# The last attention stage in rounds of eight heads

**Profiler page.** How to read it: one execution, slowest core, us unless ns; L and a number is a source line. 1 busy time by engine, 2 the same in 40 slices (tenths; PEclk the granted TensorE clock), 3 DMA queues, 4 the chain that set the end, 5 groups by cost and what they waited for, 6 DMA issues and landing times.

```text
span 259.0 us, 5552 instructions; the slowest of 8 cores (254.0 to 259.0 us)
## 1 busy us (share of the span) xinstructions
PE 240.5 (93%) x2002; PEld 195.2 (75%) x2002; DVE 151.0 (58%) x351; ACT 142.3 (55%) x484; POOL 128.4 (50%) x143
## 2 busy tenths in 40 slices
PE   4979989999999989988999999999979998899994
PEld 2847867888888868856888888887759886677773
DVE  3516587555648975525555555542563248899863
ACT  1356656466666632557655566552335447776760
POOL 2087735758667773108422552441633976773000
PEclk9968999999999999999999999999988999999999
DMA  4969997243230003000100000000000000000000
GB/s 90 215 120 246 239 287 244 61 131 97 74 92 0 3 0 94 23 1 0 42 0 3 0 3 0 1 3 0 18 1 0 3 0 0 3 3 15 4 15 25
DMA packets 11005, 13.95 MB, mean 54 GB/s; under 512 B 993, under 2 KB 7778, under 8 KB 10978
## 3 DMA queue, kind: packets, MB, share of 16 engines
q1 hardware_dynamic: 10832, 13.53, 19.8%
q10 hardware_dynamic: 146, 0.07, 0.1%
HBM read 13.27 MB, written 0.33 MB: 53 GB/s over the span
## 4 chain that ended last, share of the span: by engine, by line
PE 78%; DVE 11%; ACT 5%; issue 2%; POOL 2%; DMA 1%; DVEq 0%; POOLq 0%; ACTq 0%
PE pA L664 18%; PE pB L664 14%; PE pY L664 12%; PE pS L664 12%; PE pO L664 8%; PE pT_ L742 6%; ACT prob L530 3%; PE pS L816 2%; DVE nmx L1094 2%; PE pY L974 2%; PE pT_ L974 1%; DVE oT L1114 1%; DMA ident<-in_ident 1%; PE pS L810 1%; DVE prob L1046 1%
## 5 line engine op out<-in xcount | busy, mean ns | idle before, releaser
L530 ACT ACTIVATE prob<-pS,nmx 128x128 f32<-128x128 f32 x160 | 56.4, 379 | 26.8 <-DVE nmx L1094 26.8
L391 POOL TENSOR_TENSOR prob<-prob,rden 128x512 f32<-128x512 f32 x40 | 40.8, 1040 | 55.4 <-DVE rden L1103 55.2
L1094 DVE TENSOR_REDUCE nmx<-pS 128x4 f32<-128x512 f32 x40 | 25.7, 685 | 31.3 <-PE pS L664 31.3
L530 ACT ACTIVATION_READ_ACCUMULATOR prob<-pS,nmx 128x1 f32 x160 | 34.8, 217 | 0.0
L521 ACT ACTIVATE pT<-pT_ 128x512 f32<-128x512 f32 x29 | 17.6, 608 | 30.4 <-PE pT_ L742 30.2
L1088 DVE COPY kT<-pB 128x512 f32<-128x512 f32 x20 | 13.8, 689 | 21.9 <-PE pB L664 21.9
L742 PE MATMUL pT_<-ident,prob 128*128 128x128 f32 x160 | 24.5, 276 | 1.8 <-ACT pT L521 1.4
L664 PE MATMUL pS<-kT,qT 64*128 64x128 f32 x320 | 23.5, 286 | 1.6 <-ACT prob L530 1.3
L664 PEld LDWEIGHTS pS<-kT,qT 64*128 64x128 f32 x320 | 19.7, 189 | 6.2 <-issue 6.2
L742 PEld LDWEIGHTS pT_<-ident,prob 128*128 128x128 f32 x160 | 19.1, 141 | 6.2 <-issue 3.3
L664 PE MATMUL pO<-pT,V 128*64 128x128 f32 x320 | 21.9, 279 | 0.7 <-ACT pT L521 0.7
(11 more groups left out here) (247 smaller groups left out, 561.2 us busy)
## 6 DMA issues: line engine op xcount, KB each, us to landing
staging<-in_k SPq DMA_DIRECT2D x5, 320.0 KB, 7.5
staging<-in_v SPq DMA_DIRECT2D x4, 320.0 KB, 4.5
staging<-in_q SPq DMA_DIRECT2D x3, 320.0 KB, 3.9
strA<-in_wo SPq DMA_DIRECT2D x1, 800.0 KB, 10.2
strB<-in_wo SPq DMA_DIRECT2D x1, 800.0 KB, 7.2
staging<-in_q_rest SPq DMA_DIRECT2D x3, 240.0 KB, 4.7
row<-in_rows SPq DMA_DIRECT2D x1, 640.0 KB, 11.3
staging<-in_w SPq DMA_DIRECT2D x2, 320.0 KB, 2.9
```

Source lines behind the costliest of these rows:

```text
L391: pool.tensor_tensor(v, v, rden[:, u % 2, hh, :].unsqueeze(2).broadcast_to([P, B, N]), ALU.mult).then_inc(norm_done, 1)
L530: last = nc.scalar.activation(prob[:, u % 2, hh, b * N:(b + 1) * N], pS[hh][:, b * N:(b + 1) * N], ACT.Exp, bias=nmx[:, u % 2, hh, b:b + 1 ...
L1094: nc.vector.tensor_reduce(nmx[:, u % 2, hh, :], pS[hh][:, :].rearrange("p (b n) -> p b n", b=B), AX.X, ALU.max, negate=True).then_inc(m_do ...
```

**Starting point.**

| what | value |
|---|---|
| time, median of 3 (lowest to highest) | 261.08 us (258.39 to 261.16) |
| profiled execution: its own time; span of its slowest core | 260.75 us; 259.0 us |
| spans of the 8 cores | 254.0 to 259.0 us |
| busy over the span: TensorE / VectorE / ScalarE / GpSimd | 93 / 58 / 55 / 50% |
| 205 to 215 us: busy TensorE, VectorE, ScalarE | 10.00, 5.13, 5.48 us |
| 215 to 225 us: the same | 8.54, 7.49, 7.00 us |
| 225 to 250 us: the same | 24.96, 22.85, 18.53 us |
| granted TensorE clock from 200 us on | 1.00 |

**Task.**

```python
# x: 32 sequences x 128 tokens x 160; ctx: 32 x 128 x 256
# layer 0: two attentions of 20 heads of 64, a gated feed-forward, each with a norm and a residual
# layer 1, the last stage:
q = _split_heads(hidden_states @ Wq.T, H)          # H = 20 heads of D = 8
k = _split_heads(text @ Wk.T, H)                   # text: the first 77 context tokens
v = _split_heads(text @ Wv.T, H)
out_text = _merge_heads(_attend(q, k, v, sm_scale))
k_ip = _split_heads(ip @ Wk_ip.T, H)               # ip: the other 51 tokens
v_ip = _split_heads(ip @ Wv_ip.T, H)
out_ip = _merge_heads(_attend(q, k_ip, v_ip, sm_scale))
out = out_text + IP_SCALE * out_ip
out = out @ Wo.T + bo
return out + residual
```

**Patch.** Windows go in ten rounds of two. Both score products of a round write one pair of banks (two pairs in turn); a maximum, a subtraction and an exponential take both windows at once, 1024 columns. TensorE makes the transposes of round r-2 and the values of round r-3 together, except that in rounds 2 and 7 a sequence ends between the two windows and the values are taken apart. The accumulator of values has one bank instead of two and is copied out by ScalarE at the end of each sequence; for the first three sequences the multiplication moves from VectorE to GpSimd, behind a second copy by ScalarE. Query copies stand at other places in the queues. The diff is cut to its core.

```diff
@@ -64,11 +64,12 @@
 WARM_UP, ROW_AT = 24, 2
-LAG1_T, LAG1_V = 2, 4
+ROUNDS = W1 // 2
+LAG1_T, LAG1_V = 2, 3
+SPLIT_ROUNDS = tuple(r for r in range(ROUNDS) if (2 * r + 1) % Q1 == 0)
 QGROUP = VCH // P
 GROUPS = W1 // QGROUP
 KBD_SLOTS = 8
-QUERY_AT = {4: 2, 6: 3}
 K_STACKS = 2
...
+        pAB, pS01 = (es.enter_context(nc.psum_tensor(n, [P, 1024], F32)) for n in ("pAB", "pS01"))
+        pA, pB, pS0, pS1 = (pair[:, i * 512:(i + 1) * 512] for pair in (pAB, pS01) for i in range(2))
+        pT_, pO, pY0, pY1 = (es.enter_context(nc.psum_tensor(n, [P, 512], F32)) for n in ("pT_", "pO", "pY0", "pY1"))
+        pairs = [pS01, pAB]
         pS = [pS0, pS1]
...
-        x_banks = [pT_, pA]
+        x_banks = [pT_, pY1]
...
-        qT_at = [pY0 if j < 2 else pB for j in range(GROUPS)]
-        y1 = pA[:, 0:C]
-        o1 = [bank[:, 0:OGROUPS * N] for bank in (pO, pY1)]
-        sums1 = [bank[:, OGROUPS * N:OGROUPS * N + N] for bank in (pO, pY1)]
-        r1 = pA[:, 0:OGROUPS * N]
+        qT_at = [pY0 if j < 2 else pY1 for j in range(GROUPS)]
+        y1 = pY1[:, 0:C]
+        o1, sums1 = pO[:, 0:OGROUPS * N], pO[:, OGROUPS * N:OGROUPS * N + N]
+        r1 = pY1[:, 0:OGROUPS * N]
         r1_last = [bank[:, 0:N] for bank in (pB, pT_, pY0)]
+        tops = [t[:, :, :, :].rearrange("p a h b -> p (a h b)").rearrange("p (s h) -> p s h", s=2) for t in (nmx, den)]
...
+            def attended(b):
+                pool.wait_ge(r1_copied, b + 1)
+                if b >= 2:
+                    pool.wait_ge(y1_full, b - 1)
+                pool.tensor_tensor(oT1[:, b % 2, :, :].rearrange("p k n -> p (k n)"), o_raw, r1_raw, ALU.mult).then_inc(o1_done, 1)
             for w in range(KBD_SLOTS, W1):
                 block_keys(w)
-                if w in (Q1 + LAG1_V + KBD_SLOTS - 1, W1 - 1):
-                    value_parts(2 if w < W1 - 1 else 3)
+                if w == W1 - 5:
+                    value_parts(2)
+            attended(0)
+            value_parts(3)
+            for b in range(1, B - 1):
+                attended(b)
         @block.scalar
...
-            for s in range(W1 + LAG1_V + 2):
-                w = s - LAG1_T
-                if 0 <= w < W1:
+            def turned_copies(r):
+                for i in range(2):
+                    w = 2 * r + i
                     act.wait_ge(t1_full, w + 1)
-                    if w >= 2:
-                        act.wait_ge(av1_full, w - 1)
-                    nc.scalar.activation(pT[:, w % 2, :], pT1[w % 2][:, :], ACT.Copy).then_inc(t1_done, 1)
-                w = s
-                if w < W1:
-                    act.wait_ge(sub1_done, w + 1)
-                    nc.scalar.activation(prob1[:, w % 4, :, :], prob1[:, w % 4, :, :], ACT.Exp).then_inc(e1_done, 1)
-                if s == 1:
+                    if r >= 2:
+                        act.wait_ge(av1_full, w - 3)
+                    nc.scalar.activation(pT_pairs[r % 2][i], pT1[i][:, :], ACT.Copy).then_inc(t1_done, 1)
+            def window_exps(r):
+                act.wait_ge(sub1_done, r + 1)
+                both = prob1[:, 2 * (r % 2):2 * (r % 2) + 2, :, :]
+                nc.scalar.activation(both, both, ACT.Exp).then_inc(e1_done, 1)
+            def attended_copy(b):
+                act.wait_ge(av1_full, Q1 * (b + 1))
+                if b >= 1:
+                    act.wait_ge(o1_done, b)
+                if b < B - 1:
+                    nc.scalar.activation(v_flat[:, o_at:r_at], pO[:, :], ACT.Copy).then_inc(o_copied, 1)
+                else:
+                    act.wait_ge(r1_done, B)
+                    nc.scalar.activation(o_raw, o1, ACT.Copy).then_inc(o_copied, 1)
+            def spread_copy(b):
+                act.wait_ge(r1_full, b + 1)
+                nc.scalar.activation(r1_raw, r1, ACT.Copy).then_inc(r1_copied, 1)
+            query_copy(1)
+            for r in range(ROUNDS + LAG1_V):
+                if r == 1:
                     input_copies(1)
-                if s == 3:
+                if r in (5, 8, 10):
+                    attended_copy((5, 8, 10).index(r))
+                if 0 <= r - LAG1_T < ROUNDS:
+                    turned_copies(r - LAG1_T)
+                if r == 2:
                     for b in range(2, B):
                         query_high(b)
-                if s < W1 and s % QGROUP == 1 and s // QGROUP + 1 < GROUPS:
-                    query_copy(s // QGROUP + 1)
-                b, at = divmod(s - (Q1 - 1) - LAG1_V - 1, Q1)
-                if at == 0 and 0 <= b < B:
-                    act.wait_ge(r1_done, b + 1)
-                    if b >= 1:
-                        act.wait_ge(o1_done, b)
-                    nc.scalar.activation(o_raw, o1[b % 2], ACT.Copy).then_inc(o_copied, 1)
+                if r in (6, 9, 11):
+                    spread_copy((6, 9, 11).index(r))
+                if r < ROUNDS:
+                    window_exps(r)
+                if 3 <= r < 6:
+                    query_copy(r - 1)
+            attended_copy(B - 1)
         @block.tensor
...
@@ -917,15 +953,71 @@
                 last.then_inc(qT_full, 1)
             def window_scores(w):
+                r = w // 2
                 pe.wait_ge(kbd_done, w + 1)
                 pe.wait_ge(qT1_done, w // QGROUP + 1)
-                if w < 2:
+                if r == 0:
                     pe.wait_ge(q_split, w + 1)
+                elif r == 1:
+                    pe.wait_ge(a_done, len(A_AT))
+                    pe.wait_ge(b_done, len(B_AT))
                 else:
-                    pe.wait_ge(sub1_done, w - 1)
-                mm(pS[w % 2][:, :], qT1[:, w // QGROUP % 4, w % QGROUP * N:(w % QGROUP + 1) * N], kbd[w % KBD_SLOTS],
-                   True, True).then_inc(s1_full, 1)
+                    pe.wait_ge(sub1_done, r - 1)
+                mm(pairs[r % 2][:, w % 2 * 512:w % 2 * 512 + 512], qT1[:, w // QGROUP % 4, w % QGROUP * N:(w % QGROUP + 1) * N],
+                   kbd[w % KBD_SLOTS], True, True).then_inc(s1_full, 1)
...
+            def window_transposes(r):
+                pe.wait_ge(e1_done, r + 1)
+                for i in range(2):
+                    w = 2 * r + i
+                    if w == 1:
+                        pe.wait_ge(qT1_done, 2)
+                    if r >= 1:
+                        pe.wait_ge(t1_done, w - 1)
+                    for h in range(QH):
+                        last = nc.tensor.transpose(pT1[i][:, h * N:(h + 1) * N], prob1[:, w % 4, h, :], ident[:, :])
+                    last.then_inc(t1_full, 1)
+            def window_values(w):
+                b, g = divmod(w, Q1)
+                k, first = divmod(g, GROUP_W)
+                pe.wait_ge(t1_done, w + 1)
+                pe.wait_ge(v1_done, b + 1)
+                if g == 0 and b >= 1:
+                    pe.wait_ge(o_copied, b)
+                for h in range(QH):
+                    z = (g * QH + h) * 32
+                    mm(o1[32 * h:32 * h + 32, k * N:(k + 1) * N], vx[b % 2][:, z:z + 32],
+                       pT_pairs[w // 2 % 2][w % 2][:, h * N:(h + 1) * N], g == 0, first == GROUP_W - 1)
+                for h in range(QH):
+                    last = mm(sums1[32 * h:32 * h + 32, :], sum_cols[:, g * 32:g * 32 + 32],
+                              pT_pairs[w // 2 % 2][w % 2][:, h * N:(h + 1) * N], False, g == Q1 - 1)
+                last.then_inc(av1_full, 1)
...
+            feed_forward(1, FT)
+            for r in range(1, ROUNDS + LAG1_V):
+                if r == 2:
                     input_transposes(1)
-                if s == 3:
+                if r < ROUNDS:
+                    for i in range(2):
+                        window_scores(2 * r + i)
+                if r - LAG1_V in SPLIT_ROUNDS:
+                    window_values(2 * (r - LAG1_V))
+                if 0 <= r - LAG1_T < ROUNDS:
+                    window_transposes(r - LAG1_T)
+                if r == 2:
                     for b in range(2, B):
                         queries(b)
...
+                if 3 <= r < 6:
+                    query_transposes(r - 1)
+                if r in (6, 9, 11):
+                    spread_sums((6, 9, 11).index(r))
+                if r in (7, 10):
+                    y1_product((7, 10).index(r))
+                if 0 <= r - LAG1_V < ROUNDS:
+                    for i in range(r - LAG1_V in SPLIT_ROUNDS, 2):
+                        window_values(2 * (r - LAG1_V) + i)
+            y1_product(B - 2)
+            spread_sums(B - 1)
+            y1_product(B - 1)
...
-            def shift(w):
-                sc = pS[w % 2][:, :].rearrange("p (h n) -> p h n", h=QH)
-                top = nmx[:, w % 2, :, :]
-                dve.wait_ge(s1_full, w + 1)
+            def shift(r):
+                sc = pairs[r % 2][:, :].rearrange("p (h n) -> p h n", n=N)
+                to = prob1[:, 2 * (r % 2):2 * (r % 2) + 2, :, :].rearrange("p w h n -> p (w h) n")
+                top = tops[r % 2]
+                dve.wait_ge(s1_full, 2 * r + 2)
```

(136 more changed lines are left out.)

**Outcome.** New time over old: 1.0135, so slower.

| | before | after |
|---|---|---|
| median of 20 executions (lowest to highest) | 260.98 us (258.39 to 261.61) | 262.24 us (259.70 to 262.44) |
| profiled execution: time; span of its slowest core | 260.75; 259.0 us | 262.16; 260.4 us |
| busy TensorE / VectorE / ScalarE / GpSimd | 93 / 58 / 55 / 50% | 91 / 56 / 55 / 50% |

The changed kernel is slower, by less than 2%. The ratio of the comparison is 1.0135, with a 95% interval of 1.0103 to 1.0167; the medians lie 1.26 us apart, a ratio of 1.0048. Both say slower, and they differ in size.

What follows compares the result with a forecast made beforehand. The prediction took TensorE to set the pace in the last stage. A gain of 2.5 us against a loss of 3.3 us made net +0.8 us, so 261.8 us, range 258.0 to 265.3 us.

Steps and rivals of the forecast that it cites:

- the case of no real change: Whole kernel: likeliest outcome, 261.8 us, chance 0.42.
- its loss: Start, third query copy and end of the last stage together: 3.3 us lost.
- TensorE sets the pace, and side by side in a round it saves the change between narrow value products and wide ones: Last stage, 1.44 us a window on TensorE: scores save some 0.20 us and values 0.15 us in a round.
- Net gain 2.5 us: Last stage's rounds: 3.5 us saved in ten rounds, about 1 us given back by split rounds and some scores.
- VectorE's saving is off the path: Last stage: VectorE's saved instruction starts don't count, its round 2.4 to 2.7 us against TensorE's 2.5 to 2.9 us.
- The residual begins 1.1 us later: Start of the last stage: first shift takes both windows behind the last hidden tile, delaying the residual about 1.1 us.
- A new hole of 1.8 to 2.5 us at the third query copy: Before round 4's scores: TensorE waits 1.8 to 2.5 us for ScalarE's copy, made only behind round 3's exponentials.
- The last reciprocal stands behind the result of batch 2: 0.4 us: End of the kernel: the last reciprocal waits behind batch 2's result, 0.4 us lost.
- Coarser rounds wait for VectorE, 265.0 us: Last stage, clearly slower: hole not refilled, each round's scores wait 0.3 us more for VectorE; 265.0 us, slower's chance 0.31.
- The start's holes overlap waits already there, 258.5 us: Start of the last stage, way to faster: its holes overlap existing waits; 258.5 us, chance of faster 0.27.

Runs made afterwards that it cites:

- all repairs: The changed kernel with all query copies ahead of their round's exponential, the end reordered, and the first round's shift window by window: 256.60 us, ratio to before 0.9785.
- the end reordered: The changed kernel with the last reciprocal ahead of batch 2's result, and the last spreading product no longer waiting for that result: 260.99 us, ratio to before 0.9996.

**Why the prediction was right in direction and short in both sums.**

The kernel that was forecast at 261.8 us took 262.24 us, against 260.98 us before. By the medians the loss is 0.5%, by the comparison's ratio 1.35% (1.03 to 1.67%); both are under 2%, so the case of no real change, held likeliest at 0.42, is what came. The forecast lies 0.44 us off, and part of that is luck: its gain was 0.9 us too small and its loss 1.3 us too small, and the two errors nearly cancelled.

The main cause of the slower time is that the last stage's rounds of two windows save 3.4 us, nearly all of it on TensorE, and the new order of the small work between them costs 4.6 us. Largest of these is a hole of 2.35 us in TensorE: the scores of round 4 need ScalarE's third query copy, which the change put behind the exponential of round 3, and that waits for the maxima and subtractions of round 3. With this one copy moved ahead of the exponential the kernel took 259.69 us, 2.55 us less.

| part of the account | from | us |
|---|---|---|
| third query copy behind an exponential | moved alone: 262.24 to 259.69 | +2.55 |
| first maxima and subtractions of both windows at once, behind VectorE's work on the last feed-forward tile | put back on top of that: 259.69 to 258.59 | +1.1 |
| last two query copies behind their exponentials | what is left of 262.24 to 256.60, with all repaired: 5.64 - 2.55 - 1.1 - 1.25 | +0.74 |
| last reciprocal behind the result of batch 2 | 1.25 by the end reordered alone (262.24 to 260.99), less 1.0 for an output product that ran ahead of the last values before the change and behind them after it | +0.25 |
| the rounds themselves | 260.98 to 256.60 with all repaired, less the same 1.0 | -3.4 |
| sum | | +1.2 |

That the parts add up to the 1.26 us measured proves nothing, as the third and the last are what the others leave; they are uncertain by a few tenths. The traces check the last one: from the residual to the last values the kernel before needs 37.7 us, 1.0 us of them for the output product that has since moved, and the kernel with all repairs 33.5 us. That is 3.2 us less, and 3.1 us less of busy TensorE. No run isolates the last two query copies. The trace of the changed kernel shows 0.5 us of their wait, as the product that spreads the sums waits for the fifth copy:

```profile
235.00 0.58 ACT L628 ACTIVATE c_all<-pY 128x512 fp32r<-128x512 f32 x1
...
235.72 0.91 PE L704 MATMUL pY<-V,spread 128*128 128x128 f32 x6 [0.50 <-ACT c_all L628]
```

Step by step:

- "TensorE sets the pace, and side by side in a round it saves the change between narrow value products and wide ones": right. A plain round takes 2.62 us, against 2 x 1.44 us. With all repairs but TensorE's queue window by window the kernel took 260.86 us instead of 256.60 us, though maxima, subtractions and exponentials stayed at 1024 columns; 2.6 us of that are busy TensorE, the rest is mostly waiting. In the plain rounds each change between narrow products (weights of 128x32) and wide ones (128x128) shows as 0.17 to 0.20 us of idle weight load. The Trainium skill, "TensorEngine Tiling (Array Packing)", key properties, says that changing the tiling mode drains TensorE; the trace agrees.
- "Net gain 2.5 us": mis-sized, the runs make it 3.4 us and the traces 3.2 us. The forecast had 3.5 us in ten rounds and subtracted 1 us for split rounds and for scores that already sat behind wide products. Only 2.6 us are shown to be the queue's order, 8 x 0.33 us; which part of the change made the other 0.6 to 0.8 us stays open.
- "VectorE's saving is off the path": right. Maxima and subtractions of two windows went from 2.7 us to 2.4 us, and with TensorE's queue put back window by window this saving didn't show: 260.86 us, as the kernel before.
- "The residual begins 1.1 us later": right, 1.18 us in the trace, and 1.1 us in the time. VectorE set this time: before the change it did the maxima and subtractions of the first window while it waited for ScalarE's last gate of the feed-forward, and in the changed kernel it had no gap over 0.4 us from 214.4 to 225.7 us.
- "A new hole of 1.8 to 2.5 us at the third query copy": right in place and kind, 2.35 us in the trace and 2.55 us in the time. (The profile names GpSimd's key blocks as what TensorE waited for; with the copy moved ahead, the scores started 0.08 us after GpSimd had begun the block named.) The sum of the losses had taken only 1.8 us of it. This is where it fell short, 3.3 us against 4.6 us, together with the fourth and fifth copy (0.74 us), whose wait the forecast didn't see.
- "The last reciprocal stands behind the result of batch 2: 0.4 us": right in place, 0.25 us net. In the trace the end behind the last values is 1.4 us longer, but 1.0 us of it is work that left the stretch ahead.
- "Coarser rounds wait for VectorE, 265.0 us", the way to clearly slower: not seen. In the changed kernel a plain round took 2.62 us, and with the third query copy moved ahead the whole hole came back in the time.
- "The start's holes overlap waits already there, 258.5 us": not seen either. With the third query copy moved ahead, the first maxima and subtractions put back window by window gave back 1.10 us of the 1.2 us by which they bring the start forward.

**What to carry to other kernels.**

When instructions are merged into wider rounds, look at what stood between the small ones: a copy that was one exponential away from its reader is now a whole round's chain away. Put copies that only feed a later product ahead of the wide instruction that waits for another engine, and let the last short chain (reciprocal, spread, product) start before work that nobody waits for. Where the chain of waits names an engine and leaves some tenths of "issue" behind it, look for another input of the same instruction that ended just before it started.

**What the runs showed of the hardware.**

Shortening the way to a hole isn't free. With only the maxima and subtractions of the first round put back window by window, all work up to the hole came 1.2 us earlier and the kernel got slower by 0.65 us, because seven of eight cores fell from 2.4 to 1.2 GHz at a hole as long as before (2.34 to 2.35 us on every core of both kernels): two score products behind it took 1.07 us instead of 0.70 us, and four transposes 0.85 us instead of 0.44 us. In the changed kernel itself one of eight fell, and one of eight with only its end reordered. What tips it isn't settled: the holes are equally long, and no run varied their length. When the hole was closed, all cores stayed at 1.00 from 200 to 250 us, with the first round as before or as changed.
